# One shared semaphore for the two inputs of a scan and of an fp32 product in a GRU step

## The chip, the core and the metric

The kernel runs on one core of a Trainium2 chip. Its time is the device time of one execution in microseconds (us). The engines are TensorE (PE for matmuls, PEld for weight loads), VectorE (DVE), ScalarE (ACT), GpSimd (POOL) and SyncE (SP). They run their own instruction streams and meet at semaphores only.

## What is computed

Two blocks work on x of shape (16, 128, 128): B = 16 sequences, T = 128 time steps, C = 128 channels. The part that sets the order of everything is the recurrence of the second block:

```
def step(H, xs):                       # once for each of 128 time steps
    xz, xr, xh = xs
    Z = sigmoid(xz + H @ Whz.T + bhz)
    R = sigmoid(xr + H @ Whr.T + bhr)
    H_tilda = tanh(xh + R * H @ Whh.T + bhh)
    H_new = Z * H + (1.0 - Z) * H_tilda
    Y = H_new @ Whq.T + bhq
```

Around it lie the first block (a low-rank conditional layer with gelu, then a feed-forward net with ternary weights), which makes the x of the recurrence, and a feed-forward net with 32 experts of which a router picks one per token, which reads Y.

## The kernel before

**Layout.** Channels lie on the 128 partitions. A time step is 16 columns (one for each sequence). 16 time steps make a chunk of N = 256 columns, and there are K = 8 chunks. The program has no loop at run time: for chunk k and step t of 0 to 15 every engine's instructions are written out by hand, with step = 16k + t. While the recurrence of chunk k runs, the first block of chunk k + 1 or later and the experts of chunk k - 1 are worked off in pieces between its instructions: on TensorE in `before` (ahead of the candidate's product) and `behind` (after it), on DVE in `wide_any`, on ACT between the sigmoids and the tanh and after the tanh. Spare matmuls (`stream`) fill the rest of TensorE.

**One step of the recurrence.** The old state is h. z\*h (`zh`) and (1-z)\*tanh (`m`) are kept apart, their sum is the new h, and both are split into 16-bit parts for TensorE.

- TensorE: an early, coarse version of r's sum goes to bank O (L1021 to L1028; its last part multiplies the top half of `m`); the exact sums of r and z go to banks RH and Z (L1197, L1198; the last parts multiply `m_lo_part`).
- ACT: sigmoid of the early sum, `r_early` (L481, counts `early_made`); sigmoid of the exact sum, `factors` (L485, counts `r_made`); sigmoid of z (L487); `keep` = 1 - z (L511).
- DVE: the early product -r_early\*h into `state[..., 1]` (L940, counts `rh_hi`); then the scan (L945), which multiplies h by the exact r and adds the early product, so that `parts` holds what the coarse product left out.
- TensorE: the candidate's fp32 product, `whh_neg` by the early product (printed as L1591, two passes, since it is fp32); then the 16-bit product with `parts` (L1198, `RH<-parts,gru_hi`), which ends the candidate's sum.
- ACT: tanh in place (L516). DVE: `m` (L958), `m_lo_part` (L960), the new h (L961).

`m_lo_part` (L960), `m` (L958), the tanh (L516) and both sigmoids have one wait each and no separate one. `g_lo` (L596), which counts its semaphore by two, has its single wait (for the copy `g_hi` on ACT) as a separate instruction. On TensorE the condition of a matmul stands on its weight load.

Of the kernel before, what the change touches and what calls it, by code (L numbers as in the profile page):

```python
# [24 lines left out]
ALU = mybir.AluOpType  # L25
ACT = mybir.ActivationFunctionType
# [47 lines left out]
def build(nc, xsT, first, second, ffn, gru, gate_bias, consts, expand, router,  # L74
          w1, w2, whq_rows, biases, outT):
    ctx = ExitStack()
    with ctx:
        def sb(name, shape, dt=F32):
            return ctx.enter_context(nc.sbuf_tensor(name, shape, dt))
# [4 lines left out]
        def sem(name):  # L84
            return ctx.enter_context(nc.semaphore(name))
# [63 lines left out]
        factors = sb("factors", [128, 2, B, 2])  # L149
# [79 lines left out]
        def first_hid_bank(half, j):  # L229
# [33 lines left out]
        exp_hid_mm, exp_hi, exp_lo, exp_out_mm, res_made, out_sent = (sem(n) for n in  # L263
            ("exp_hid_mm", "exp_hi", "exp_lo", "exp_out_mm", "res_made", "out_sent"))
        r_mm, z_mm, cand_mm = sem("r_mm"), sem("z_mm"), sem("cand_mm")
        r_made, z_made, keep_made, cand_made, h_made = (sem(n) for n in
            ("r_made", "z_made", "keep_made", "cand_made", "h_made"))
        rh_hi = sem("rh_hi")
        zh_full, m_full = sem("zh_full"), sem("m_full")
        early_mm, early_made, slots_set = sem("early_mm"), sem("early_made"), sem("slots_set")  # L270
        whh_neg_made = sem("whh_neg_made")
# [81 lines left out]
        def _(act):  # L353
# [54 lines left out]
            def w1_high(c):  # L408
                if c == 0:
                    act.wait_ge(w1_in, 16)  # L410
                nc.scalar.copy(w1_hi[:, cols(c)], w1_sb[:, cols(c)]).then_inc(w1_hi_made, 1)
# [55 lines left out]
            for k in range(K):  # L467
                par, experts, feed, last = k % 2, k > 0, k < K - 1, k == K - 1
                hidden_at, late = LAST_HIDDEN_AT if last else HIDDEN_AT, FIRST_LATE * (k == 0)
                for t in range(STEPS):  # L470
                    p, step = t % 2, k * STEPS + t
                    at = slice(t * B, (t + 1) * B)
                    r_in, z_in = RH_bank[par][:, at], Z_bank[par][:, at]

                    if step == 0:
                        act.wait_ge(r_mm, 1)
                        nc.scalar.activation(r_early[:, p, :], r_in, ACT.Sigmoid).then_inc(early_made, 1)
                    else:
                        act.wait_ge(early_mm, step)  # L480
                        nc.scalar.activation(r_early[:, p, :], early_r[:, at], ACT.Sigmoid).then_inc(early_made, 1)  # L481
                    act.wait_ge(r_mm, step + 1)
                    if step == 0:
                        act.wait_ge(slots_set, 1)
                    nc.scalar.activation(factors[:, p, :, 1], r_in, ACT.Sigmoid).then_inc(r_made, 1)  # L485
                    act.wait_ge(z_mm, step + 1)
                    nc.scalar.activation(z_sb[:, p, :], z_in, ACT.Sigmoid).then_inc(z_made, 1)  # L487

                    if k == 0 and t < 2:
                        first_relu(1, 2 * t)  # L490
                    if k == 0 and t in (2, 3, 6):
                        w2_high((2, 3, 6).index(t))
                    if k == 0 and t == 4:
                        w1_high(1)
                    if k == 0 and t == 5:
                        x1_first_high(1)
                    if feed and 1 <= t - late < 1 + NF:
                        ffn_relu_high(k + 1, t - late - 1)
                    if k == 0 and t == 12:
                        w1_high(3)  # L500
                    if feed and t == (13 if k == 0 else 8):
                        x1_high(k + 1)
                    if k < K - 2 and t == 11:
                        error_function(k + 2)
                    if k < K - 2 and t == 14:
                        g_high(k + 2)
                    if k == K - 2 and t == 11:
                        nc.scalar.activation(bhq_all[:], idle[:], ACT.Identity,
                                             bias=vec[:, V_BHQ:V_BHQ + 1]).then_inc(bhq_made, 1)
                    act.wait_ge(z_made, step + 1)  # L510
                    nc.scalar.activation(keep[:, p, :], z_sb[:, p, :], ACT.Copy, bias=1.0,  # L511
                                         scale=-1.0).then_inc(keep_made, 1)

                    act.wait_ge(cand_mm, step + 1)
                    c_io = RH_bank[par][:, N + t * B:N + (t + 1) * B]
                    nc.scalar.activation(c_io, c_io, ACT.Tanh).then_inc(cand_made, 1)  # L516

                    if feed and 1 <= t - late < 1 + NF:
                        ffn_relu_full(k + 1, t - late - 1)
                    if k == 0 and t < 2:  # L520
                        first_relu(1, 2 * t + 1)
                    if k == 0 and t in (3, 6):
                        w1_high((3, 6).index(t) * 2)
                    if k == 0 and t == 15:
                        w2_high(3)
                    if k == 0 and t == 4:
                        error_function(1)
                    if k == 0 and t == 5:
                        g_high(1)
                    if k == 0 and 11 <= t < 15:  # L530
                        expander(t - 11)
                    if experts and t == 0:
                        y_high(k - 1)
                    if experts and t == (3 if last else 5):
                        turned_masks(k - 1)
                    if last and t == 9:
                        last_y_high(0)
                    if last and t == 11:
                        last_turned(0)
                    if experts and t in hidden_at:  # L540
                        expert_high(k - 1, hidden_at.index(t))
                    if last and t >= 12:
                        last_relu(0, 2 * t - 24)
# [8 lines left out]
        def _(dve):  # L552
# [375 lines left out]
            for k in range(K):  # L928
                par, experts, feed, last = k % 2, k > 0, k < K - 1, k == K - 1
                for t in range(STEPS):  # L930
                    p, q = t % 2, (t + 1) % 2
                    step = k * STEPS + t
                    old = slot(step)
                    h_old, h_new = state[:, old, :, 0], state[:, step % (2 * STEPS) + 1, :, 0]
                    cand = RH_bank[par][:, N + t * B:N + (t + 1) * B]

                    dve.wait_ge(early_made, step + 1)
                    dve.wait_ge(h_made, step + 1)
                    nc.vector.scalar_tensor_tensor(out=state[:, old, :, 1], in0=r_early[:, p, :], scalar=-1.0, in1=h_old,  # L940
                                                   op0=ALU.mult, op1=ALU.mult).then_inc(rh_hi, 1)

                    dve.wait_ge(r_made, step + 1)
                    dve.wait_ge(rh_hi, step + 1)
                    nc.vector.tensor_tensor_scan(parts[:, p].rearrange("p b s -> p (b s)"),  # L945
                                                 factors[:, p].rearrange("p b s -> p (b s)"),
                                                 state[:, old].rearrange("p b s -> p (b s)"), 0.0,
                                                 ALU.mult, ALU.add).then_inc(rh_lo, 1)
                    dve.wait_ge(z_made, step + 1)
                    nc.vector.tensor_tensor(zh[:, q, :], z_sb[:, p, :], h_old, ALU.mult).then_inc(zh_full, 1)  # L950

                    wide_any(k, t, 0)
                    dve.wait_ge(zh_full, step + 1)
                    nc.vector.tensor_tensor(zh_lo_part[:, q, :], zh[:, q, :], zh_top(q), ALU.subtract).then_inc(zh_lo, 1)  # L954

                    narrow(k, t)
                    dve.wait_ge(cand_made, step + 1)
                    nc.vector.tensor_tensor(m[:, q, :], keep[:, p, :], cand, ALU.mult).then_inc(m_full, 1)  # L958
                    dve.wait_ge(m_full, step + 1)
                    nc.vector.tensor_tensor(m_lo_part[:, q, :], m[:, q, :], m_top(q), ALU.subtract).then_inc(m_lo, 1)  # L960
                    nc.vector.tensor_tensor(h_new, zh[:, q, :], m[:, q, :], ALU.add).then_inc(h_made, 1)  # L961

                    wide_any(k, t, 1)
# [15 lines left out]
        def _(pe):  # L979
# [571 lines left out]
            for k in range(K):  # L1551
# [4 lines left out]
                for t in range(STEPS):  # L1556
                    p = q = t % 2
                    step = k * STEPS + t
# [24 lines left out]
                    else:  # L1583
                        before(k, t, step)

                    pe.wait_ge(r_made, step + 1)
                    pe.wait_ge(rh_hi, step + 1)
                    c_out = RH_bank[par][:, N + t * B:N + (t + 1) * B]
                    if step == 0:
                        project_first(2, 0, 128)  # L1590
# [99 lines left out]
```

## Time and profile before

| | |
|---|---|
| median of 3 runs | 237.51 us (237.18 to 238.22) |
| the profiled execution's own time | 236.89 us |
| its span, first to last instruction | 235.1 us |
| busy share PE, DVE, ACT | 97%, 82%, 70% |
| instructions PE, DVE, ACT | 3569, 1172, 835 |
| granted TensorE clock | 1.000 of full speed |

The busy share of PE counts matmuls from their start to their modelled end, and these overlap, so 97% doesn't say that the engine has no room. Separate waits are not counted as busy.

### The profile page before, as it was taken

The numbers are of one execution on the slowest core, as the hardware profiler recorded it, in microseconds if no ns is written. First come the engines' busy times: TensorE is split into PE (matmuls) and PEld (weight loads), VectorE is DVE, ScalarE is ACT, GpSimd is POOL, SyncE is SP. The second block draws the span as 40 slices with busy tenths as digits, with TensorE's granted clock in tenths as the row PEclk, the third lists the DMA queues.
The fourth block names the chain that finished last, engine by engine and source line by source line (L and its number), as shares of the span: only waits on it lengthen the run. The fifth ranks groups of instructions, "written<-read, shape, count | busy, mean of one in ns | idle before, by whom it ended". The sixth has DMA issues, their size and how long they took to land.

```text
span 235.1 us, 9859 instructions
## 1 busy us (share of the span) xinstructions
PE 228.8 (97%) x3569; PEld 197.6 (84%) x3569; DVE 193.7 (82%) x1172; ACT 165.5 (70%) x835; POOL 6.7 (3%) x18
## 2 busy tenths in 40 slices
PE   8999999999999999999999999999999999999995
PEld 8988888888888888888888887888888887888895
DVE  3878889999988898888988898888888897878883
ACT  4767887876768776877768775877668776576752
POOL 5310000000000000000000000000000000000000
PEclk9999999999999999999999999999999999999999
DMA  6920000000000000000000000000000000000000
GB/s 205 372 82 7 3 0 4 3 4 1 3 25 1 3 4 4 22 3 4 4 22 4 3 3 3 25 3 4 0 25 6 3 0 3 26 3 1 4 25 22
DMA packets 3369, 5.52 MB, mean 23 GB/s; under 512 B 558, under 2 KB 2138, under 8 KB 3322
## 3 DMA queue, kind: packets, MB, share of 16 engines
q1 hardware_dynamic: 3314, 4.90, 6.1%
q8 instruction: 28, 0.46, 0.8%
q14 instruction: 19, 0.16, 0.2%
q10 hardware_dynamic: 8, 0.01, 0.0%
HBM read 3.85 MB, written 1.05 MB: 21 GB/s over the span
## 4 chain that ended last, share of the span: by engine, by line
PE 91%; DVE 4%; issue 2%; ACT 1%; DVEq 0%
PE RH L1591 14%; PE RH L1198 8%; PE O L1111 8%; PE F L1089 8%; PE Z L1198 7%; PE O L1028 6%; PE F L1095 2%; PE Z L1239 2%; PE RH L1197 2%; PE RH L1235 2%; PE RH L1050 2%; PE Z L1224 2%; PE Z L1213 2%; PE Z L1197 2%; PE O L1004 1%
## 5 line engine op out<-in xcount | busy, mean ns | idle before, releaser
L1591 PEld LDWEIGHTS RH<-state,whh_neg 128*128 128x128 f32 x256 | 38.1, 188 | 18.7 <-ACT factors L485 8.0
L1591 PE MATMUL RH<-state,whh_neg 128*128 128x16 f32 x256 | 46.4, 257 | 1.2
L516 ACT ACTIVATE RH<-RH 128x16 f32<-128x16 f32 x128 | 21.5, 168 | 28.6 <-PE RH L1198 24.6
L945 DVE TENSOR_TENSOR_SCAN parts<-factors,state 128x32 f16<-128x32 f32 x128 | 28.8, 225 | 14.2 <-DVE state L940 1.5
L481 ACT ACTIVATE r_early<-O 128x16 f32<-128x16 f32 x127 | 23.4, 184 | 23.4 <-PE O L1028 19.6
L940 DVE SCALAR_TENSOR_TENSOR state<-r_early,state 128x16 f32<-128x16 f32 x128 | 22.6, 177 | 10.9 <-ACT r_early L481 9.5
L511 ACT ACTIVATE keep<-z_sb 128x16 f32<-128x16 f32 x128 | 28.2, 220 | 2.3
L960 DVE TENSOR_TENSOR m_lo_part<-m 128x16 f16<-128x16 f32 x128 | 22.4, 175 | 4.4
L485 ACT ACTIVATE factors<-RH 128x16 f32<-128x16 f32 x128 | 23.8, 186 | 3.0
L1198 PE MATMUL RH<-parts,gru_hi 128*128 128x16 f16 x128 | 23.3, 182 | 0.5 <-DVE parts L945 0.5
L958 DVE TENSOR_TENSOR m<-keep,RH 128x16 f32<-128x16 f32 x128 | 21.9, 171 | 2.3 <-ACT RH L516 1.3
L644 DVE SCALAR_TENSOR_TENSOR hid_lo<-F,hid_hi 128x256 f16<-128x256 f32 x56 | 23.4, 418 | 0.0
L1028 PE MATMUL O<-m,gru_hi 128*128 128x16 bf16 x127 | 23.1, 182 | 0.0
L1198 PE MATMUL Z<-zh_lo_part,gru_hi 128*128 128x16 f16 x127 | 22.2, 175 | 0.6
L487 ACT ACTIVATE z_sb<-Z 128x16 f32<-128x16 f32 x128 | 22.8, 178 | 0.0
L1198 PE MATMUL RH<-m_lo_part,gru_hi 128*128 128x16 f16 x127 | 22.4, 177 | 0.0
L1197 PE MATMUL Z<-zh,gru_lo 128*128 128x16 bf16 x127 | 21.9, 173 | 0.0
L961 DVE TENSOR_TENSOR state<-zh,m 128x16 f32<-128x16 f32 x128 | 21.7, 169 | 0.0
L389 ACT ACTIVATE hid_hi<-F 128x256 f16<-128x256 f32 x56 | 21.2, 379 | 0.5 <-issue 0.2
L954 DVE TENSOR_TENSOR zh_lo_part<-zh 128x16 f16<-128x16 f32 x128 | 21.4, 167 | 0.1
L1198 PE MATMUL Z<-zh,gru_hi 128*128 128x16 bf16 x127 | 21.5, 169 | 0.0
L1198 PE MATMUL Z<-m_lo_part,gru_hi 128*128 128x16 f16 x127 | 21.5, 169 | 0.0
(310 smaller groups left out, 958.4 us busy)
## 6 DMA issues: line engine op xcount, KB each, us to landing
w_sb<-w SPq DMA_DIRECT2D x2, 512.0 KB, 5.6
outT<-res SPq DMA_DIRECT2D x7, 128.0 KB, 1.9
xs_sb<-xsT SPq DMA_DIRECT2D x1, 640.0 KB, 7.3
ffn_sb<-ffn SPq DMA_DIRECT2D x2, 256.0 KB, 3.7
first_sb<-first SPq DMA_DIRECT2D x1, 279.0 KB, 3.1
second_sb<-second SPq DMA_DIRECT2D x1, 256.0 KB, 4.7
xs_sb<-xsT SPq DMA_DIRECT2D x1, 256.0 KB, 5.0
gru_sb<-gru SPq DMA_DIRECT2D x1, 256.0 KB, 5.2
```

The source lines that it names most:

```text
L481: nc.scalar.activation(r_early[:, p, :], early_r[:, at], ACT.Sigmoid).then_inc(early_made, 1)
L485: nc.scalar.activation(factors[:, p, :, 1], r_in, ACT.Sigmoid).then_inc(r_made, 1)
L487: nc.scalar.activation(z_sb[:, p, :], z_in, ACT.Sigmoid).then_inc(z_made, 1)
L511: nc.scalar.activation(keep[:, p, :], z_sb[:, p, :], ACT.Copy, bias=1.0, scale=-1.0).then_inc(keep_made, 1)
L644: nc.vector.scalar_tensor_tensor(out=hid_lo[:, c % 4, :], in0=F_bank[c % 2][:, 0:N], scalar=0.0, in1=hid_hi[:, c % 4, :], op0=ALU.max, op1 ...
L940: nc.vector.scalar_tensor_tensor(out=state[:, old, :, 1], in0=r_early[:, p, :], scalar=-1.0, in1=h_old, op0=ALU.mult, op1=ALU.mult).then_i ...
L945: nc.vector.tensor_tensor_scan(parts[:, p].rearrange("p b s -> p (b s)"), factors[:, p].rearrange("p b s -> p (b s)"), state[:, old].rearr ...
L960: nc.vector.tensor_tensor(m_lo_part[:, q, :], m[:, q, :], m_top(q), ALU.subtract).then_inc(m_lo, 1)
L1028: return mm(early_r[:, t * B:(t + 1) * B], gru_hi[:, WHR, :], part, start=False, stop=False, skip_group_check=True)
L1197: mm(out, gru_lo[:, WHR + gate, :], part, start=False, stop=False, skip_group_check=True)
L1198: return mm(out, gru_hi[:, WHR + gate, :], part, start=False, stop=low, skip_group_check=True)
L1591: mm(c_out, whh_neg[:], state[:, slot(step), :, 1], start=False, stop=False, skip_group_check=True)
```

## The change

`r_made` and `rh_hi` go. A new semaphore `scan_in` is counted up by one by the exact sigmoid (L485, on ACT) and by one by the early product (L940, on DVE). The scan and the fp32 product each wait for it once, for twice the number of steps. No arithmetic, buffer, matmul or order of instructions is altered.

```diff
-        r_made, z_made, keep_made, cand_made, h_made = (sem(n) for n in
-            ("r_made", "z_made", "keep_made", "cand_made", "h_made"))
-        rh_hi = sem("rh_hi")
+        z_made, keep_made, cand_made, h_made = (sem(n) for n in ("z_made", "keep_made", "cand_made", "h_made"))
+        scan_in = sem("scan_in")
...
-                    nc.scalar.activation(factors[:, p, :, 1], r_in, ACT.Sigmoid).then_inc(r_made, 1)
+                    nc.scalar.activation(factors[:, p, :, 1], r_in, ACT.Sigmoid).then_inc(scan_in, 1)
...
                     nc.vector.scalar_tensor_tensor(out=state[:, old, :, 1], in0=r_early[:, p, :], scalar=-1.0, in1=h_old,
-                                                   op0=ALU.mult, op1=ALU.mult).then_inc(rh_hi, 1)
-
-                    dve.wait_ge(r_made, step + 1)
-                    dve.wait_ge(rh_hi, step + 1)
+                                                   op0=ALU.mult, op1=ALU.mult).then_inc(scan_in, 1)
+
+                    dve.wait_ge(scan_in, 2 * step + 2)
                     nc.vector.tensor_tensor_scan(parts[:, p].rearrange("p b s -> p (b s)"),
...
-                    pe.wait_ge(r_made, step + 1)
-                    pe.wait_ge(rh_hi, step + 1)
+                    pe.wait_ge(scan_in, 2 * step + 2)
                     c_out = RH_bank[par][:, N + t * B:N + (t + 1) * B]
```

## Rows read from the trace of the kernel before

**Rows 1.** Groups by line: line, engine, op, tiles, shapes, count | busy, mean ns | idle before.

```profile
L1591 PEld LDWEIGHTS RH<-state,whh_neg 128*128 128x128 f32 x256 | 38.1, 188 | 18.7 <-ACT factors L485 8.0
L516 ACT ACTIVATE RH<-RH 128x16 f32<-128x16 f32 x128 | 21.5, 168 | 28.6 <-PE RH L1198 24.6
L945 DVE TENSOR_TENSOR_SCAN parts<-factors,state 128x32 f16<-128x32 f32 x128 | 28.8, 225 | 14.2 <-DVE state L940 1.5
L960 DVE TENSOR_TENSOR m_lo_part<-m 128x16 f16<-128x16 f32 x128 | 22.4, 175 | 4.4
```

**Rows 2.** Timeline, from one tanh to the next (chunk 4): start us, duration us, instruction.

```profile
121.19 0.17 ACT L516 ACTIVATE RH<-RH 128x16 f32<-128x16 f32 x1 [0.28 <-PE RH L1198]
121.39 0.17 DVE L958 TENSOR_TENSOR m<-keep,RH 128x16 f32<-128x16 f32 x1
...
121.59 0.18 DVE L960 TENSOR_TENSOR m_lo_part<-m 128x16 f16<-128x16 f32 x1
121.61 0.10 PEld L1028 LDWEIGHTS O<-m,gru_hi 128*128 128x128 f16 x1
121.62 0.18 PE L1028 MATMUL O<-m,gru_hi 128*128 128x16 bf16 x1
...
121.84 0.18 ACT L481 ACTIVATE r_early<-O 128x16 f32<-128x16 f32 x1
...
122.05 0.19 ACT L485 ACTIVATE factors<-RH 128x16 f32<-128x16 f32 x1
122.05 0.18 DVE L940 SCALAR_TENSOR_TENSOR state<-r_early,state 128x16 f32<-128x16 f32 x1
...
122.33 0.23 DVE L945 TENSOR_TENSOR_SCAN parts<-factors,state 128x32 f16<-128x32 f32 x1
122.34 0.30 PEld L1591 LDWEIGHTS RH<-state,whh_neg 128*128 128x128 f32 x2 [0.16 <-ACT factors L485]
...
122.55 0.23 ACT L511 ACTIVATE keep<-z_sb 128x16 f32<-128x16 f32 x1
122.61 0.10 PEld L1198 LDWEIGHTS RH<-parts,gru_hi 128*128 128x128 f16 x1
122.61 0.18 PE L1198 MATMUL RH<-parts,gru_hi 128*128 128x16 f16 x1
...
122.83 0.17 ACT L516 ACTIVATE RH<-RH 128x16 f32<-128x16 f32 x1
```

**Rows 3.** Timeline around `g_lo` in chunk 0, ACT and DVE.

```profile
22.77 0.40 ACT L406 CAST g_hi<-g 128x256 f16<-128x256 f32 x1
...
23.27 0.43 DVE L596 TENSOR_TENSOR g_lo<-g,g_hi 128x256 f16<-128x256 f32 x1
```

**Rows 4.** Timeline, a step whose `before` holds pieces of the first block's output (chunk 4, t = 5).

```profile
128.48 0.18 ACT L481 ACTIVATE r_early<-O 128x16 f32<-128x16 f32 x1
...
128.70 0.18 DVE L940 SCALAR_TENSOR_TENSOR state<-r_early,state 128x16 f32<-128x16 f32 x1
...
128.78 0.10 PEld L1004 LDWEIGHTS O<-hid_hi,wq 128*128 128x128 f16 x1
...
128.92 0.27 PE L1005 MATMUL O<-hid_lo,wq 128*128 128x256 f16 x1
```

**Rows 5.** Timeline, a step in which TensorE comes late (chunk 0, t = 10).

```profile
30.85 0.27 PE L1005 MATMUL O<-hid_lo,wq 128*128 128x256 f16 x1
30.85 0.30 PEld L1591 LDWEIGHTS RH<-state,whh_neg 128*128 128x128 f32 x2
...
31.10 0.17 PE L1198 MATMUL RH<-parts,gru_hi 128*128 128x16 f16 x1
```

**Rows 6.** Who waited for whom: us in total, times, longest us.

```profile
DVE parts L945 <- DVE state L940: 1.5, 5, 0.5
```

**Rows 7.** Timeline of DVE around one of these late scans (chunk 1, t = 8).

```profile
53.92 0.18 DVE L940 SCALAR_TENSOR_TENSOR state<-r_early,state 128x16 f32<-128x16 f32 x1
54.28 0.22 DVE L945 TENSOR_TENSOR_SCAN parts<-factors,state 128x32 f16<-128x32 f32 x1 [0.19 <-DVE state L940]
```

## The prediction

> **What bounds the kernel now.** I read the groups by line first, for durations and for the idle time ahead of each instruction; then the timeline of single steps, to see who follows whom; then the waits, for what departs from the pattern.
>
> The timeline shows a ring of dependent work, and one turn of it is one time step [rows 2]. From tanh to tanh, with the gap from each end to the next start in brackets: tanh 0.17 (0.03), `m` 0.17 (0.05 to the weight load, 0.06 to the matmul), early product on TensorE 0.18 (0.04), `r_early` 0.18 (0.03), L940 0.18 (0.10), scan 0.23 (0.05), product with `parts` 0.18 (0.04), tanh again. The sum is 1.64 us, and the two tanhs stand at 121.19 and 122.83, 1.64 apart. So the ring leaves no time over: every nanosecond taken out of one of its gaps shortens the step, unless something beside the ring comes in its place. Two more signs: `r_early` starts at 121.84 [rows 2] and four steps later at 128.48 [rows 4], 1.66 us per step, though quite different filler runs on TensorE in these steps; and the tanh sat idle for 28.6 us in all, 24.6 of them put down to the product with `parts` [rows 1]. TensorE at 97% busy is therefore filled, not limiting, with the few exceptions below.
>
> One gap of the ring is unlike the others: 0.10 us from the end of L940 to the scan. Everywhere else the next DVE or ACT instruction starts 0.03 to 0.04 after what it waits for. The groups give it more finely. Ahead of the scan DVE was idle for 14.2 us in 128 steps [rows 1]. Of these, 1.5 us belong to five late scans [rows 6]; without them the five would have 0.10 each, so 1.0 us is excess, and 13.2/128 = 0.103 us is the regular gap. Ahead of `m_lo_part`, which also waits for the DVE instruction in front of it, but by its own condition alone, it was 4.4/128 = 0.034 us [rows 1]. The difference is 0.069 us a step. TensorE shows the same: the load of the fp32 product starts 0.11 after the end of L940, the load for the early product 0.05 after the end of `m` [rows 2].
>
> **What the change does, part by part.**
>
> *It takes out 128 separate waits on DVE.* `rh_hi` is the separate wait, and it is the last thing to come true, since the scan's gap is counted from the end of L940, which ends together with the exact sigmoid (122.23 and 122.24 [rows 2]). After the change the scan has one condition of its own. It then starts as `m_lo_part` does, 0.034 after L940, or 0.03 after the sigmoid, as `m` does after the tanh [rows 2]. The trace of before has no wait for a semaphore that two engines count, so the bounds of the new gap are: at the low end 0.03, the smallest gap between dependent DVE or ACT work here; at the high end 0.18, that of a late scan (53.92 + 0.18 = 54.10 to 54.28 [rows 7]). I take 0.034, the row nearest in engine, producer and form of wait: gain 0.069 a step.
>
> *Is it the separate wait, and not the scan, that costs the 0.07?* `g_lo` isn't a scan and has a separate wait: its input ends at 23.17, it starts at 23.27, 0.10 later [rows 3]. And on TensorE the load L1004, with a separate wait for `early_made`, starts 0.12 after `r_early` ends (128.66 to 128.78 [rows 4]), against 0.05 with a condition of its own [rows 2]. Three kinds of instruction, one surplus of 0.06 to 0.07. L940 itself has a separate wait too (`h_made`), which was fulfilled long before, and starts 0.03 after `r_early` [rows 2]: a separate wait costs only where it is the last to come true.
>
> The Trainium skill says otherwise in "VectorE: DVE Perf Modes", section "The DRAIN you can't avoid": the pause between two dependent operations is the pipe running empty, and a semaphore adds nothing. By it the scan's gap would stay at 0.10 and the sum would be nought; by the rows it is 0.069. The 0.034 gap ahead of `m_lo_part`, also right behind a DVE instruction of the same size, speaks against it here.
>
> *It takes out 128 separate waits on TensorE.* The load of the fp32 product moves from 0.11 to 0.05 after L940. That doesn't lie on the ring: the product with `parts` follows the end of the scan by 0.05 [rows 2]. But it must keep out of the ring's way. Where TensorE is late, the product with `parts` starts 0.25 after the fp32 product's load (30.85 to 31.10 [rows 5]). Counted from the end of L940: after the change the scan allows the product at 0.034 + 0.225 + 0.05 = 0.31, TensorE at 0.05 + 0.25 = 0.30. Cover of 0.01, thin but there, if the load can start at 0.05. The fullest steps are those with pieces of the first block's output in `before`: there the last filler matmul starts at 128.92, L940 ends at 128.88 [rows 4], and a weight load can start together with the filler matmul ahead of it (both 30.85 [rows 5]). So the load can stand at 128.92, 0.04 after L940. The filler still fits.
>
> *Where the ring isn't the limit.* Stepping through all 128 steps in the timeline, I find eight others. In the first step of chunk 0, in its t = 10 [rows 5] and in the first step of chunk 7, TensorE comes late with filler, and the product waits for it: gain 0. In t = 9 of chunk 0 and t = 1 of chunk 7 TensorE takes over after about half: 0.035 each. In t = 6 to 8 of chunk 0 matmuls of the projection stand between the fp32 product and the product with `parts`, so TensorE's start counts: 0.06 each.
>
> *What is beside the ring.* ACT has z, a wide copy or relu and `keep` between the exact sigmoid and the tanh. `keep` starts at 122.55, the tanh at 122.83, and would now start at 122.76, still 0.21 behind `keep` [rows 2]. What DVE does behind the scan moves with the scan; what all engines do between the tanh and `r_early` moves with the tanh. SyncE and GpSimd have no part in it. ACT's count costs as before, only on another semaphore.
>
> **Sum.** 120 x 0.069 + 3 x 0.06 + 2 x 0.035 = 8.28 + 0.18 + 0.07 = 8.5 us. The profiled execution took 236.89 us (span 235.1), so 228.4 (span 226.6). The median of the runs is 0.62 above that execution: 237.51 - 8.5 = 229.0 us.
>
> **Rivals.**
>
> *The shared semaphore costs something.* The two counts come within 0.01 us of each other in nearly every step [rows 2]. If the second is held up by the first, the scan starts later. No row prices it; between the bounds of nothing and the 0.08 by which a late scan is late [rows 6, 7] I take the middle, 0.04. Gain 0.029 x 123 = 3.6 us: 233.9 us. "TensorE: Matmul & The Clock Gate" of the Trainium skill, section on the per-tile semaphore tail, has increments serialize at about 26 ns; as an estimate by that page, 123 x 0.026 = 3.2 us would be lost of the 8.5, and the time would be 232.2. No run here shows it yet.
>
> *Slower, by the same place.* If two counts so close together make the waiting scan miss the first look, as whatever held up the five late scans did, every step pays 0.08. From 0.069 on the change loses. 123 x (0.08 - 0.069) = 1.4 us: 238.9 us. For it: late scans do exist, at this very instruction. Against: five in 128, and before the change.
>
> *The load of the fp32 product doesn't move* (a two-pass load might need its sequencer time anyway). Then the product with `parts` stands at 0.11 + 0.25 = 0.36 instead of 0.38 after L940: gain 0.02 x 123 = 2.5 us, 235.0 us. L1004 against L1028 speaks against it [rows 2, 4].
>
> *No change.* The 0.10 is the pipe of DVE between two dependent operations, whatever the wait: 237.5 us. Rows 3 and `m_lo_part` speak against it. This is the outcome that the skill's section on the DRAIN would give.
>
> *More.* The five late scans are late because of the separate wait, and go: another 1.0 us, 228.0 us.
>
> **How the numbers follow.** Forecast 0.75, with a range of its own of 228.2 to 229.8 (0.01 us of rounding either way in half the steps); late scans gone 0.06; shared semaphore at half price 0.07; load doesn't move 0.03; no change 0.05; slower 0.04. A measurement here tells about 0.5%, 1.2 us. Faster: 0.75 + 0.06 + 0.07 + 0.03 = 0.91; same 0.05; slower 0.04. The range of 227.7 to 232.3 takes in the forecast, the late scans gone and a shared semaphore that costs a third of 0.08 or less.
>
> **What would show it.** In the profile after: 128 fewer separate waits on DVE and on TensorE; idle time ahead of L945 down from 14.2 us to about 4.4 + 1.0; the scan 0.03 behind L940; the load of the fp32 product 0.05 behind it; the product with `parts` still 0.05 behind the scan's end; steps of 1.57 to 1.58 us; all other gaps as they are. A scan's gap between 0.04 and 0.10 would mean the shared semaphore; a product more than 0.05 behind the scan would mean TensorE in the ring; a longer gap ahead of `r_early` or the tanh would mean that filler or ACT took the place of what was won.

## The result, and the profile after

The changed kernel takes 227.38 us (median of 4 runs, 226.92 to 227.43) against 237.87 for the kernel before beside it (4 runs, 237.18 to 238.39): ratio 0.9556, interval 0.9525 to 0.9587. It is 10.5 us faster. The forecast was 8.5 us and 229.0 us, with a range from 227.7; the time lies 0.3 us below it. The direction and the main mechanism were right; the size fell short and the time lies outside the range.

The page of the changed kernel, groups by line (line, engine, op, tiles | busy, mean ns | idle before). L943 is the scan (before: L945), L1588 the fp32 product's load (before: L1591), L958 `m_lo_part`:

```profile
L1588 PEld LDWEIGHTS RH<-state,whh_neg 128*128 128x128 f32 x256 | 38.1, 188 | 11.3 <-DVE state L939 2.1
...
L515 ACT ACTIVATE RH<-RH 128x16 f32<-128x16 f32 x128 | 21.5, 168 | 19.3 <-PE RH L1196 17.1
L943 DVE TENSOR_TENSOR_SCAN parts<-factors,state 128x32 f16<-128x32 f32 x128 | 28.7, 224 | 4.5
...
L958 DVE TENSOR_TENSOR m_lo_part<-m 128x16 f16<-128x16 f32 x128 | 22.4, 175 | 4.4
```

The busy times are those of [rows 1]; what went is idle time. Ahead of the scan it fell from 14.2 to 4.5 us, to the same as ahead of `m_lo_part`: 4.5/128 = 0.035 us. The forecast here was 4.4 + 1.0; the 1.0 of late scans has gone too, and the row of [rows 6] has no successor. The idle time ahead of the tanh fell from 28.6 to 19.3. The trace holds 128 fewer separate waits on DVE (379 to 251) and on TensorE (208 to 80), as forecast.

One step in the timeline (start, duration), the same one as in [rows 2]:

```profile
117.11 0.18 ACT L484 ACTIVATE factors<-RH 128x16 f32<-128x16 f32 x1
117.12 0.18 DVE L939 SCALAR_TENSOR_TENSOR state<-r_early,state 128x16 f32<-128x16 f32 x1
...
117.33 0.22 DVE L943 TENSOR_TENSOR_SCAN parts<-factors,state 128x32 f16<-128x32 f32 x1
117.35 0.30 PEld L1588 LDWEIGHTS RH<-state,whh_neg 128*128 128x128 f32 x2
...
117.61 0.18 PE L1196 MATMUL RH<-parts,gru_hi 128*128 128x16 f16 x1
...
117.83 0.17 ACT L515 ACTIVATE RH<-RH 128x16 f32<-128x16 f32 x1
```

L939 ends at 117.30; the scan follows by 0.03 (before 0.10), the load by 0.05 (before 0.11), the product with `parts` follows the scan by 0.06, the tanh follows that by 0.04. Two engines count the one semaphore within 0.01 us of each other, and the scan (0.035 us in the mean) waits no longer than `m_lo_part` does for a semaphore with one producer (0.034).

**Where the 10 us are.** The tanh (one line, 128 instructions) marks the steps. Its first and last start, kernel before and then changed kernel (count, duration min/median/max, first and last start):

```profile
L516 ACT ACTIVATE RH<-RH x128: 168/168/168, 13.7 to 227.0; 128x16 f32<-128x16 f32 x128
```

```profile
L515 ACT ACTIVATE RH<-RH x128: 168/168/168, 12.9 to 217.1; 128x16 f32<-128x16 f32 x128
```

In the timeline's finer numbers the time between the two is 213.27 us before and 204.13 after: 9.14 less. The start is 0.80 earlier, and what follows the last tanh is 8.1 us in both. That makes 9.94 of the 9.97 us between the profiled executions' own times (236.89 and 226.92). Step t below runs from the tanh of t - 1 to that of t. Taking the 127 step lengths of before minus those of after, one by one:

| steps | gain, us |
|---|---|
| 103 ordinary steps, 0.068 each (1.650 to 1.580) | 7.05 |
| 8 steps in which TensorE is late or takes over, or close to the mean | 0.30 |
| 6 steps (t = 13 of chunk 0, t = 7 of chunks 1, 3 to 6) | 0.01 |
| 9 steps in which a DVE instruction came late, before or after | 1.57 |
| t = 7 of chunk 2 (1.796 to 1.579) | 0.22 |
| sum (before rounding) | 9.14 |

The last three lines are what the forecast hadn't got. The third cost 0.4 us of it. The fourth gave 0.95 us more than nine regular gains of 0.068. The fifth gave 0.2 us, and it belongs to both: t = 7 of chunk 2 is a step of the third kind, in which DVE's `m` is queued behind a wide instruction, but in the changed kernel a late early product in the step before it (1.650 to 1.837) moves the tanh back, and when it comes DVE has passed the wide instruction (`m` stands 0.03 us behind the tanh). The two steps together gained 0.03 us.

### The profile page after: what moved, and what is told of

Read it like the earlier page. It is cut to its first block, busy times and chain, and to the rows that moved or that the text cites. A ratio compares the mean times of both kernels' runs of the same rounds, so it can differ in the third digit from the quotient of the medians.

```text
span 225.1 us, 9603 instructions
## 1 busy us (share of the span) xinstructions
PE 220.0 (98%) x3569; PEld 195.8 (87%) x3569; DVE 193.3 (86%) x1172; ACT 165.1 (73%) x835; POOL 7.3 (3%) x18
## 4 chain that ended last, share of the span: by engine, by line
PE 94%; DVE 3%; issue 1%; ACT 0%; DVEq 0%
PE RH L1588 12%; PE O L1109 9%; PE F L1087 9%; PE RH L1196 8%; PE Z L1196 7%; PE O L1026 6%; PE RH L1195 3%; PE F L1093 3%; PE Z L1237 3%; PE RH L1233 2%; PE RH L1048 2%; PE Z L1222 2%; PE O L1002 2%; PE Z L1195 2%; PE Z L1211 2%; PE L L1059 2%
## 5 line engine op out<-in xcount | busy, mean ns | idle before, releaser
L1588 PEld LDWEIGHTS RH<-state,whh_neg 128*128 128x128 f32 x256 | 38.1, 188 | 11.3 <-DVE state L939 2.1
L1588 PE MATMUL RH<-state,whh_neg 128*128 128x16 f32 x256 | 45.8, 255 | 0.3 <-DVE state L939 0.2
L515 ACT ACTIVATE RH<-RH 128x16 f32<-128x16 f32 x128 | 21.5, 168 | 19.3 <-PE RH L1196 17.1
L943 DVE TENSOR_TENSOR_SCAN parts<-factors,state 128x32 f16<-128x32 f32 x128 | 28.7, 224 | 4.5
L939 DVE SCALAR_TENSOR_TENSOR state<-r_early,state 128x16 f32<-128x16 f32 x128 | 22.6, 176 | 10.9 <-ACT r_early L480 9.7
L958 DVE TENSOR_TENSOR m_lo_part<-m 128x16 f16<-128x16 f32 x128 | 22.4, 175 | 4.4
L1023 PE MATMUL O<-x_hi,gru_hi 128*128 128x16 f16 x127 | 21.5, 170 | 0.0
L1019 PE MATMUL O<-ones,gbias 128*128 128x16 f16 x127 | 21.5, 170 | 0.0
```

What stands on the lines that cost most here:

```text
L1588: mm(c_out, whh_neg[:], state[:, slot(step), :, 1], start=False, stop=False, skip_group_check=True)
```

## Experiments

Times between the first and last tanh ("loop" below) are read from each run's timeline. For one kernel they repeat within 0.02 us, while whole executions of the kernel before ranged from 235.79 to 239.97 us; so the loop tells small effects apart where the times don't.

### Which of the two waits counts, and does a separate wait cost by itself

**TensorE alone waits separately** (`early_made`, long fulfilled, becomes the load's own condition, `scan_in` the separate wait):

```diff
+                    pe.wait_ge(early_made, step + 1)
                     pe.wait_ge(scan_in, 2 * step + 2)
```

> The changed kernel, in which TensorE alone waits for the shared semaphore by a separate instruction again; the scan on DVE keeps its own condition. Theory A (the separate wait costs 0.07 us on DVE and 0.06 on TensorE where it is the last to come true, and the ring of dependent work runs through the scan, with TensorE only 0.01 to 0.05 us behind it): the scan starts 0.034 us after the early product, the fp32 product's load 0.115 after it, and the product with parts at 0.115 + 0.25 = 0.365 instead of 0.316, so TensorE is now in the ring and the steps take 1.63 us instead of 1.58; against before 120 x 0.02 us plus what the late scans and the start gave, 233.5 to 235.5 us. Theory B (only the scan's wait counts, TensorE has room): 1.58 us a step and about 227.5 us. Theory C (what was won came from two engines' shorter programs in equal parts): about 232.5 us with both gaps halved in effect.

Measured: 231.12 us (230.89 to 233.35), ratio 0.9713 (0.9627 to 0.9798), loop 207.82 us. One step, L939 ending at 121.98:

```profile
122.01 0.22 DVE L943 TENSOR_TENSOR_SCAN parts<-factors,state 128x32 f16<-128x32 f32 x1
122.09 0.30 PEld L1589 LDWEIGHTS RH<-state,whh_neg 128*128 128x128 f32 x2 [0.16 <-issue]
...
122.34 0.17 PE L1196 MATMUL RH<-parts,gru_hi 128*128 128x16 f16 x1
...
122.54 0.17 ACT L515 ACTIVATE RH<-RH 128x16 f32<-128x16 f32 x1
```

The load is 0.11 after L939, and the product with `parts` now hangs on it: 0.25 behind the load, 0.11 behind the scan's end instead of 0.06. Steps take 1.612 us, not the 1.63 expected: the product itself is recorded at 0.169 us where it comes behind TensorE's own work, and at 0.182 in the changed kernel, where it waited for the scan (means of 128), and it follows the load by 0.246, not 0.25. So TensorE's wait is in the ring once the scan's is gone: left as it was, it would have cost 204.13 to 207.82, 3.7 of the 9.1 us. Theory B falls, and with it the thought that the scan alone mattered; C gave a time near this one for another reason, and the gaps, not halved but each whole on its engine, are against it. The sign of A is right; its size isn't, as 231.12 lies 2.4 us below its range.

**DVE alone waits separately:**

```diff
+                    dve.wait_ge(early_made, step + 1)
                     dve.wait_ge(scan_in, 2 * step + 2)
```

> The changed kernel, in which DVE alone waits for the shared semaphore by a separate instruction ahead of the scan; TensorE keeps its own condition. Theory A: the scan is 0.103 us behind the early product again, the fp32 product's load stays at 0.053, steps of 1.65 us, 236.5 to 238 us, as before the change. Theory B' (the shared semaphore itself, not the separate instruction, made the difference): 1.58 us a step, about 227.5 us. Theory C: about 232.5 us.

Measured: 237.28 us, ratio 1.0001 (0.9961 to 1.0041), loop 213.13 us. Its page:

```profile
L1589 PEld LDWEIGHTS RH<-state,whh_neg 128*128 128x128 f32 x256 | 38.1, 188 | 11.3 <-DVE state L939 1.9
...
L944 DVE TENSOR_TENSOR_SCAN parts<-factors,state 128x32 f16<-128x32 f32 x128 | 28.8, 225 | 14.3 <-ACT factors L484 1.5
```

TensorE keeps its gain (11.3 us idle ahead of the load) and it is worth nothing, since the scan's 14.3 us are back. The shared semaphore is there and wins nothing: what counts is whether the wait that comes true last stands on the instruction itself or apart from it. The two engines' gains don't add up: alone, DVE's is worth 5.5 us of the loop, TensorE's 0.1, both together 9.1. The 5.5 and the 9.1 each hold 1.1 to 1.2 us that don't come from the gaps: in those two kernels DVE has 128 records fewer, and its late instructions fall elsewhere (see below). By ordinary steps alone DVE's side gave 0.038 us a step, both together 0.068.

**A second wait that is fulfilled early** (the order reversed, so that `scan_in` is the scan's own condition and `early_made` the separate one; DVE has its 128 instructions again):

```diff
                     dve.wait_ge(scan_in, 2 * step + 2)
+                    dve.wait_ge(early_made, step + 1)
```

> The changed kernel with a second, separate wait ahead of each scan, for early_made, which has been fulfilled since before the early product; DVE has as many instructions as before the change. Theory A: a separate wait that is not the last to come true costs nothing: scan 0.034 us behind the early product, steps of 1.58 us; the time is that of the changed kernel within 0.8 us, and what it is more is what late DVE instructions at the engine's instruction fetches cost (12 fetches instead of 11). Rival (every separate instruction costs sequencer time, whenever it is fulfilled): 0.07 us a step back, about 236.5 us, or 0.02 a step for its mere passing, about 230 us.

Measured: 228.91 us (228.56 to 229.08), ratio 0.9611 (0.9541 to 0.9681), loop 205.21 us, ordinary steps 1.580. One step:

```profile
118.27 0.18 DVE L939 SCALAR_TENSOR_TENSOR state<-r_early,state 128x16 f32<-128x16 f32 x1
...
118.49 0.23 DVE L944 TENSOR_TENSOR_SCAN parts<-factors,state 128x32 f16<-128x32 f32 x1
```

The scan follows L939 by 0.035 us in most steps, as in the changed kernel. A separate wait costs where it is the last to come true, and not by its mere passing. The loop is 1.08 us longer than that of the changed kernel. DVE instructions are late at the very seven steps at which the kernel before had them (1.40 us), the two late ones of the changed kernel are gone (0.53 less), and t = 7 of chunk 2 is back at 1.796 us (0.22). That led to the next group.

### The late DVE instructions

**The kernel before again:**

> The kernel before, unchanged, for a second profile. If the five late scans (1.5 us) and the late early products (0.3 us in chunk 0 t = 3, 0.2 in chunk 6 t = 4) belong to fixed places of DVE's program, where it fetches instructions, they stand at the same steps again with much the same lengths. If they are chance, they stand elsewhere or are gone, and the span moves by up to 1.5 us with them. The first tanh, at 13.7 us in the first profile and 12.9 in the changed kernel, shows whether the 0.8 us of the start is chance: then it is not at 13.7 again.

The same late scans at the same steps, five of 0.08 to 0.35 us (the first profile has 0.08 to 0.37), and a loop of 213.27 us, equal to the first within 0.01. Here is one that stood at 144.31 in the first profile (chunk 4, t = 14):

```profile
145.30 0.18 DVE L940 SCALAR_TENSOR_TENSOR state<-r_early,state 128x16 f32<-128x16 f32 x1
145.93 0.22 DVE L945 TENSOR_TENSOR_SCAN parts<-factors,state 128x32 f16<-128x32 f32 x1 [0.46 <-DVE state L940]
```

The first tanh is at 15.3 us instead of 13.7, and the execution took 238.47. So the late scans are fixed, and the start varies from one execution to the next; why isn't shown. Counting all records of DVE in the trace, separate waits included, from 0, the late ones have the numbers

```
before             63  320  448  959  1088  1215  1343
changed kernel     191  447
```

which is 63 or 64 more than a multiple of 128 each time. There are twelve such places in the kernel before. The other five held the new h (191), `m_lo_part` (575) and `m` (703, 831, 1471). `m` and `m_lo_part` are on the ring, and they weren't late: 0.033 us behind the tanh and 0.034 behind `m`, as everywhere. So a place of this kind doesn't always cost time, even with a member of the ring on it.

**The kernel before, moved by three places:**

```diff
             nc.vector.memset(factors[:], 0.0).then_inc(slots_set, 1)
+            for i in range(3):
+                nc.vector.memset(unread[:, i:i + 1], 0.0)
```

> The kernel before with three tiny DVE memsets of an unread tile ahead of everything, so that all later DVE instructions stand three places later; the two semaphores stay. Theory D (every 128th DVE instruction, numbers 63, 191, 319 and so on in the records, comes late, and it costs the ring only where the early product, the scan or its separate wait stands there, as in 7 of 12 places of the kernel before): with three places more none of them does, the late scans and late early products are gone, and the time from the first to the last tanh falls from 213.27 to 211.8 us (less 0.30, 0.08 three times, 0.37, 0.35, 0.21), the whole time by 1.5 us, the scan's gap staying at 0.103. Theory E (the late scans belong to certain steps, by what DMA or TensorE do there): they stand at the same steps, 213.3 us between the tanhs.

All seven late instructions are gone from their steps: the idle time ahead of the scan is 13.2 us on the page, 0.103 a step with nothing over.

```profile
L948 DVE TENSOR_TENSOR_SCAN parts<-factors,state 128x32 f16<-128x32 f32 x128 | 28.8, 225 | 13.2
```

Theory E falls. But the loop is 212.73, not 211.8: theory D's list of places that hurt was too short. Four of the places now hold a wide instruction between `zh` and `m`, or its separate wait, and it comes late as well:

```profile
107.51 0.15 DVE L953 TENSOR_TENSOR zh<-z_sb,state 128x16 f32<-128x16 f32 x1
107.88 0.42 DVE L645 SCALAR_TENSOR_TENSOR hid_lo<-F,hid_hi 128x256 f16<-128x256 f32 x1 [0.22 <-issue]
...
108.30 0.17 DVE L961 TENSOR_TENSOR m<-keep,RH 128x16 f32<-128x16 f32 x1
```

`m` is queued behind it, and the step takes 1.89 us. The whole time, 236.17 us, ratio 0.9959 (0.9914 to 1.0005), doesn't tell 0.5 us apart. What the run shows is that the late instructions go by their place in DVE's program, and not by the step.

**The changed kernel, moved by 22 places** (the same edit with 22):

> The changed kernel with 22 such memsets, after which four early products, each behind its separate wait for h_made, stand at late places instead of two. Theory D: four late early products of 0.25 to 0.3 us at steps other than those of the changed kernel, 204.13 + 0.5 = 204.7 us between the tanhs. Theory E: the two late ones stay at chunk 0 t = 15 and chunk 2 t = 6.

Measured: 227.69 us in one run, loop 204.69 us, as forecast. Four early products, numbers 63, 191, 447 and 575, came late, at t = 1 and 13 of chunk 0, t = 4 of chunk 2 and t = 0 of chunk 3; the old two are gone. The sum agrees partly by luck: the four cost 0.91 us and the old two had cost 0.53, which makes 0.38, and another 0.22 is t = 7 of chunk 2, back at 1.794 us.

### The steps that won nothing

Behind the scans of t = 6 of chunks 1 to 6, and of t = 12 of chunk 0, DVE evacuates the first block's result ahead of `zh_lo_part` and `m`, so that the steps to the next tanh are long. In the kernel before (chunk 4) `m` already stood 0.14 us behind the tanh there, not 0.03; L558 is the evacuation:

```profile
130.96 0.48 DVE L558 SCALAR_TENSOR_TENSOR x<-O,first_sb,xs_sb 128x256 f32<-128x256 f32 x1
...
131.13 0.17 ACT L516 ACTIVATE RH<-RH 128x16 f32<-128x16 f32 x1 [0.29 <-PE RH L1198]
...
131.44 0.16 DVE L958 TENSOR_TENSOR m<-keep,RH 128x16 f32<-128x16 f32 x1
```

The same place in the changed kernel, where the evacuation is L557:

```profile
125.15 0.10 PEld L1002 LDWEIGHTS O<-hid_hi,wq 128*128 128x128 f16 x1
...
125.29 0.27 PE L1003 MATMUL O<-hid_lo,wq 128*128 128x256 f16 x1
...
125.42 0.15 DVE L948 TENSOR_TENSOR zh<-z_sb,state 128x16 f32<-128x16 f32 x1
...
125.68 0.48 DVE L557 SCALAR_TENSOR_TENSOR x<-O,first_sb,xs_sb 128x256 f32<-128x256 f32 x1
...
125.78 0.17 ACT L515 ACTIVATE RH<-RH 128x16 f32<-128x16 f32 x1 [0.21 <-PE RH L1196]
...
126.16 0.17 DVE L956 TENSOR_TENSOR m<-keep,RH 128x16 f32<-128x16 f32 x1
```

L557 starts 0.12 after the product of L1003 ends, 0.11 after `zh`, where a wide instruction otherwise follows `zh` with no pause. The tanh ends at 125.95, but `m` starts 0.21 later, not 0.03, since L557 is ahead of it. The two products, L1002 and L1003, hang on `early_made`, not on the scan: here the ring runs from `r_early` through TensorE and this evacuation, past the gap that the change closed.

**Two waits exchanged** (`early_made` becomes the own condition of the load at L1002):

```diff
-                pe.wait_ge(ffn_lo, 2 * ((n - 1) * NF + j + 1))
                 pe.wait_ge(early_made, step + 1)
+                pe.wait_ge(ffn_lo, 2 * ((n - 1) * NF + j + 1))
```

> The changed kernel with the two waits ahead of the first block's output product exchanged, so that early_made is the load's own condition and ffn_lo, long fulfilled, the separate one. Theory F (in the steps t = 7 of chunks 1 to 6 and t = 13 of chunk 0 the change won nothing because m is queued behind the DVE evacuation L563, which waits for this product, and the product for early_made): the product and the evacuation come 0.06 us earlier, the steps take 1.70 instead of 1.76 us, 7 x 0.06 = 0.4 us less between the first and last tanh (203.7 from 204.13). Rival G (these steps wait for something else, such as the masks of the experts): unchanged, 204.1.

Measured: 227.05 us, ratio 0.9578 (0.9496 to 0.9661), loop 203.74 us, 0.40 less than the changed kernel, steps of 1.71 instead of 1.77. G falls, and F holds with one difference: six of the seven steps named in it gained 0.05 to 0.06 us, t = 7 of chunk 2 (1.579 already) gained nothing, and t = 10 of chunk 0 gained 0.05 in its stead. The order in which two waits are written is worth some 0.06 us in each step where the ring runs through them. Its rows (L557 is 0.39 us behind the start of L1003 as before, but L1003 comes 0.06 sooner after `r_early`):

```profile
125.14 0.18 DVE L939 SCALAR_TENSOR_TENSOR state<-r_early,state 128x16 f32<-128x16 f32 x1 [0.20 <-ACT r_early L480]
125.16 0.10 PEld L1002 LDWEIGHTS O<-hid_hi,wq 128*128 128x128 f16 x1
...
125.69 0.48 DVE L557 SCALAR_TENSOR_TENSOR x<-O,first_sb,xs_sb 128x256 f32<-128x256 f32 x1
```

**With four memsets ahead of it:**

> The changed kernel with the exchanged waits of the run before and four tiny DVE memsets ahead of everything, after which by theory D no early product stands at one of the late places. Theories D and F together: 204.13 - 0.42 - 0.53 = 203.2 us between the tanhs, about 0.9 us less than the changed kernel as a whole. If only F holds, 203.7 or more.

Measured: 227.02 us, ratio 0.9551 (0.948 to 0.9623), loop 203.67 us. The two late early products are gone, the exchanged waits keep their gain, but a wide instruction (chunk 3, t = 14, 0.24 us) and a scan (chunk 6, t = 13, 0.08 us) are late in their place. With theory D and F together the loop should have been 203.2, 0.5 us less. Of that miss 0.32 are these two, left out by the same short list as in the run with three memsets, and 0.16 is t = 7 of chunk 2, which lost the late early product that had hidden its evacuation (1.579 to 1.739).

**Three semaphores counted by one instead of two**, on top of the exchanged waits, with eight memsets (`x1_made`, `exp_lo`, `ffn_lo`; all waits for them are scaled):

```diff
-                                               in1=xs(n), op0=ALU.add, op1=ALU.add).then_inc(x1_made, 2)
+                                               in1=xs(n), op0=ALU.add, op1=ALU.add).then_inc(x1_made, 1)
...
-                act.wait_ge(x1_made, 2 * n + 1)
+                act.wait_ge(x1_made, n + 1)
```

> The changed kernel with the exchanged waits of the ffn_order run, and with x1_made, exp_lo and ffn_lo counted by one instead of by two (all waits for them scaled), so that the DVE instructions that count them hold their wait as a condition of their own: 89 separate waits fewer on DVE. Eight tiny memsets ahead place the stream so that only one early product stands at a late place. By the theory of the separate wait the evacuation L558 starts 0.06 to 0.07 us earlier in seven steps, which m is queued behind: 7 x 0.06 = 0.4; the other 82 waits lie beside the ring and give nothing; of the 0.53 for two late early products one half stays. 203.74 - 0.4 - 0.25 = 203.1 us between the tanhs, about 1 us less than the changed kernel. Rival (the 82 waits cost sequencer time that counts): 202 us or less. Rival (nothing left to win, TensorE is full): 203.7.

Measured: 226.92 us (226.19 to 227.04), ratio 0.9532 (0.949 to 0.9573), loop 203.39 us. The evacuation gained more than expected (steps t = 7 of 1.63 us in five chunks, 0.08 less each), but two early products are late, where one was expected. In the same comparison the changed kernel had 227.69 us and 204.11 us. It has the shortest loop of the study: 0.7 us less than the changed kernel, 0.3 less than the run before it. The intervals of the whole times overlap.

**The changed kernel again:**

> The changed kernel unchanged, for a second profile and an interval. If late DVE instructions belong to fixed places, the early products of chunk 0 t = 15 and chunk 2 t = 6 are late again and the time between the tanhs is 204.1 us again; the first tanh, by the theory that the start is chance, lies anywhere between 12.9 and 15.7 us. By this the 2.0 us by which the medians beat the forecast split into 0.6 between the tanhs and the rest in the start; the ratio to before then comes to 0.957 to 0.962 over many runs.

Measured: 227.69 us (227.17 to 228.63, 6 runs), before 238.21 (11 runs), ratio 0.9572 (0.9524 to 0.9619), loop 204.11 us; the same two early products late, by the same 0.26 us. The first tanh is at 13.9 us, 0.9 later than in its first profile, and this execution took 227.83 us, 0.91 more than that one. So the 0.80 us by which the first profiles differ ahead of the first tanh can't be credited to the change.

**The clock in these executions.** The mean granted clock of TensorE is on record for every execution of the three comparisons behind these experiments, and the scatter of the kernel before goes with it. In 19 of its 37 executions there the clock was at 0.999 or more of full speed (its 2.4 GHz level), and they took 235.79 to 237.17 us; in the other 18 it was 0.978 to 0.993, and they took 237.53 to 239.97. The profiled one of 238.47 us above is an exception, at full clock with a late start. Below 0.999 were 7 of the 10 executions in which DVE alone waits separately, 1 of 10 of the kernel before moved by three places, and 1 of the 34 of all kernels in which `scan_in` is the scan's own condition. Comparing the medians of executions at full clock, within one comparison, gives nearly what the loops give:

| run | medians at full clock | apart, us | loops apart, us |
|---|---|---|---|
| before moved by three | 236.01 and 236.51 | 0.50 | 0.53 |
| TensorE alone separate | 231.12 and 236.93 | 5.81 | 5.45 |
| fulfilled early | 228.91 and 236.93 | 8.02 | 8.06 |
| waits exchanged | 227.05 and 236.51 | 9.46 | 9.53 |
| counted by one | 226.92 and 236.74 | 9.82 | 9.88 |
| changed kernel again | 227.68 and 236.74 | 9.06 | 9.16 |

So the change is worth about 9.1 us at an equal clock, and what the medians give beyond it (10.5 us in the last comparison too) goes with the lower clock of many executions of the kernel before. Every profile was of an execution at full clock, so where and why the clock fell isn't shown.

## Why the prediction was right and where it failed

- *The ring, and the 0.10 us gap as the one that can go:* right. 103 steps changed by 0.068 us each, the forecast had 0.069.
- *The separate wait as the cause:* right, and shown three ways: moved back to the scan it brings the 0.10 back with the shared semaphore in place; put there fulfilled it costs nothing; exchanged at another load it gives 0.06. By the section "The DRAIN you can't avoid" of "VectorE: DVE Perf Modes" in the Trainium skill the pause between the two is the pipe running empty and a semaphore adds nothing. This case's trace doesn't agree: 0.103 and 0.035 us stand ahead of one and the same scan, with the instruction in front of it unchanged.
- *TensorE with a cover of 0.01:* right in that the load kept out of the way after the change: the product stood 0.263 behind it, and 0.246 would have been possible, a cover of 0.017. The separate run shows what it costs when it doesn't. The rival "the load doesn't move" was priced at 235.0 us; the run of it took 231.1. The term was 0.02 us a step and measured 0.038, for the product is recorded 13 ns shorter where it didn't wait, and it follows the load by 0.246, not 0.25. Some 1.1 us of that run's 5.5 in the loop come from the late instructions and not from this term.
- *The shared semaphore costs something, and the slower rival on the same ground:* false, 0.00 us. The estimate of 26 ns, by the section "The cost: per-tile semaphore tail" of "TensorE: Matmul & The Clock Gate" in the Trainium skill, isn't borne out for two counts from two engines: the scan stands 0.035 us behind the early product, `m_lo_part` 0.034 behind `m`.
- *"What DVE does behind the scan moves with the scan":* this is a step that failed. The evacuation in seven steps moves with `early_made`, through TensorE. The chain was in the profile of before: `m` 0.14 us behind the tanh in these steps, and a step of 1.77 us where the others take 1.65. 7 x 0.069 = 0.5 us too much in the sum.
- *The late scans:* this is the step that failed most. They were seen [rows 6, 7], named as a case of their own with 1.0 us, and given a chance of 0.06, because nothing explained them. They are a fixed cost of where instructions stand, and by taking 128 records out of DVE's program the change moved all that stand behind. Net worth in the loop 1.2 us: 0.95 from seven late ones gone and two new ones, 0.22 from the one evacuation that a new one hides. That the separate wait alone made them, as the rival had it, is half right: with all instructions at the old places and the separate waits fulfilled early, the same scans stay late, by 0.15 and 0.22 us rather than 0.08 and 0.37.
- *The sum:* 8.5 us against 9.14 in the loop: 0.5 too much, 1.2 too little.
- *The range:* it was built from the costs alone, around a median of three runs of the kernel before. Of the 10.49 us between the medians of the result 9.14 are the loop, 0.80 lie ahead of the first tanh, and 0.52 is how much further the median of before stands above its profiled execution than that of the changed kernel (0.98 and 0.46). The last two aren't the change's doing as far as the runs show: the first tanh came at 12.9 to 15.7 us in twelve profiles, at 13.7 and 15.3 for before and 12.9 and 13.9 after, and in the later comparisons every execution of before above 237.5 us had a granted clock below 0.999. For the four executions of before in the result, of which three took more than 237.5, the clock isn't on record. So that the time fell 0.3 us out of the range is in part luck; that the loop gained 0.6 us more than the sum is not. A lower end 1 us further down would have held the time, and the scatter of the three runs (237.18 to 238.22) already said as much.

## What to carry to other kernels

In a chain of small dependent operations, count the waits on each instruction of the chain: the first is free, and a second one that comes true last costs 0.06 to 0.07 us each time. Merge the two counts into one semaphore, or write the one that is fulfilled last so that it becomes the instruction's own condition; do it on every engine of the chain: in ordinary steps DVE's side alone gave 0.038 us of the 0.068 here, and TensorE's alone nothing. Ask of every instruction queued ahead of a member of the chain what it hangs on itself, take the scatter of the runs into a range, and compare executions at the same granted clock.

## What the runs showed of the hardware

- A separate wait that is the last to come true adds 0.069 us on DVE and 0.062 on TensorE's weight load. Fulfilled before, it adds nothing.
- Two engines counting up one semaphore within 0.01 us of each other delay nobody: 0.035 us from the end of the early product to the scan.
- DVE came late at the records numbered 63 or 64 above a multiple of 128, in every profile, by 0.08 to 0.37 us, and not at all of these places. What the late ones have in common wasn't settled. The page names a queue q14 of kind "instruction" with 19 packets and 0.16 MB before, 18 and 0.15 after. By the "Perfetto Trace Analysis" of the Trainium skill (per-instruction lifecycle, the 4-stage model) an instruction is 64 bytes; as an estimate by that page, a packet of 8 KB would be 128 of them. The trace agrees with such a spacing: in the kernel before one packet of q14 starts 0.3 to 0.9 us behind each of the twelve places. But it starts behind, also where the instruction was late: the scan of chunk 4 had started at 144.31, and the next two packets of q14 start at 144.68 and 144.96. So the late instruction didn't wait for the bytes of that packet. What held it, asking for them or something else at the same place, is open.
- The matmul with `parts` is recorded at 0.169 us behind TensorE's own work and 0.182 when it had waited for another engine (means of 128).
- Among the 37 executions of the kernel before in the later comparisons, those with a mean granted clock of 0.978 to 0.993 took 237.53 to 239.97 us, those with 0.999 or more 235.79 to 237.17.
